# A graph layer on one core: ranks counted from both ends of each block, and the last normalisation shared by three engines in groups of seven

**Trace summary.** The page is one execution under the profiler, slowest core; times in us unless marked ns, Lnnn a source line. Parts: engine busy times, 40 slices in busy tenths (PEclk is TensorE's granted clock), DMA queues, the critical chain, the costliest instruction groups (busy, mean ns, idle before and its releaser), DMA issues.

```text
span 2103.7 us, 52048 instructions
## 1 busy us (share of the span) xinstructions
PE 1806.7 (86%) x15764; PEld 1451.3 (69%) x15764; DVE 1446.7 (69%) x3388; ACT 954.7 (45%) x3767; POOL 1560.1 (74%) x1601
## 2 busy tenths in 40 slices
PE   7877787777889998977789999897989999999794
PEld 5655555445678887855567788785778787888694
DVE  7755555555677777755567787775777687888677
ACT  5644444444444444444444444445444344444335
POOL 4777777777777777777777777777777777777745
PEclk9988878888998999988789999998899899999895
DMA  6633333345555556433355555643566644554462
GB/s 189 164 97 93 104 95 99 101 102 152 142 146 145 157 148 172 112 84 84 85 133 136 153 151 148 161 115 82 151 160 171 176 138 133 151 138 116 114 135 67
DMA packets 317819, 273.49 MB, mean 130 GB/s; under 512 B 134556, under 2 KB 266799, under 8 KB 317659
## 3 DMA queue, kind: packets, MB, share of 16 engines
q1 hardware_dynamic: 250963, 209.08, 39.1%
q0 software_dynamic: 50048, 52.95, 7.9%
q10 hardware_dynamic: 16648, 9.51, 1.7%
HBM read 186.66 MB, written 84.70 MB: 129 GB/s over the span
## 4 chain that ended last, share of the span: by engine, by line
POOL 49%; PE 20%; issue 18%; DMA 5%; DVE 4%; ACT 3%; SPq 1%; POOLq 0%; DVEq 0%; ACTq 0%
POOL scattered_rows L638 48%; PE bank L815 5%; DMA scattered_rows<-rows,slot 4%; PE bank L749 3%; PE bank L836 2%; PE bank L766 2%; PE bank L759 2%; ACT rows L920 1%; PE bank L732 1%; PE bank L716 1%; PE bank L740 1%; DMA win<-in_x 1%; PE bank L747 1%; PE bank L713 1%; ACT sq L989 1%
## 5 line engine op out<-in xcount | busy, mean ns | idle before, releaser
L638 POOL DMA_INDIRECT scattered_rows<-rows,slot x1564 | 1517.0, 970 | 495.2 <-issue 463.4
L1181 DVE TENSOR_REDUCE slot<-bank 128x4 uint32<-128x396 f32 x391 | 221.4, 566 | 456.2 <-DMA scattered_rows<-rows,slot 417.9
L815 PEld LDWEIGHTS bank<-back_all,index_f 128*128 128x128 f32 x3388 | 413.9, 196 | 16.4 <-issue 9.1
L815 PE MATMUL bank<-back_all,index_f 128*128 128x65 f32 x3388 | 410.5, 276 | 6.0 <-DVE acc L1230 6.0
L920 ACT ACTIVATE rows<-rows 128x64 f32<-128x64 f32 x1564 | 411.6, 337 | 0.1
L929 ACT COPY xg<-bank 128x256 f32<-128x256 f32 x391 | 145.9, 373 | 538.2 <-PE bank L759 504.1
L937 ACT COPY edT<-bank 128x256 f32<-128x256 f32 x391 | 143.6, 367 | 509.4 <-PE bank L740 504.0
L713 PE MATMUL bank<-hot,drop_own 128*128 128x396 bf16 x391 | 139.0, 355 | 209.0 <-DVE slot L1181 208.6
L749 PE MATMUL bank<-W2d,h 128*128 128x128 f32 x1564 | 308.5, 325 | 0.0
L766 PE MATMUL bank<-edT,W1d 128*128 128x256 f32 x782 | 281.7, 444 | 3.6 <-ACT edT L937 3.6
L749 PEld LDWEIGHTS bank<-W2d,h 128*128 128x128 f32 x1564 | 228.7, 211 | 53.6 <-issue 14.0
(11 more groups left out here) (128 smaller groups left out, 2694.1 us busy)
## 6 DMA issues: line engine op xcount, KB each, us to landing
ed<-in_edge_attr SPq DMA_DIRECT2D x390, 128.0 KB
rel_all<-relative_dst SPq DMA_DIRECT2D x194, 256.0 KB
back_all<-scattered_rows SPq DMA_DIRECT2D x98, 330.0 KB
scattered_rows<-rows,slot POOLq DMA_INDIRECT x1564
back_all<-scattered_rows SPq DMA_DIRECT2D x49, 264.0 KB, 3.5
win<-in_x SPq DMA_DIRECT2D x391, 32.0 KB
back_all<-scattered_rows SPq DMA_DIRECT2D x49, 198.0 KB, 4.1
scattered_rows<-zero ACTq DMA_DIRECT2D x14, 433.1 KB
```

Of the source, the lines that this page charges most:

```text
L638: nc.gpsimd.indirect_dma_start(out=rows_dram[:, :], out_offset=bass.IndirectOffsetOnAxis(ap=slot[:, v, j:j + 1], axis=0), in_=rows[:, v, j ...
L815: m = pe.matmul(psSums[un.half][:, b * ACC:(b + 1) * ACC], pick0[un.c][:, un.pick, b * CAP[un.c] + k, :], back0[un.c][:, un.v, b, k, 0:ACC ...
L1181: nc.vector.tensor_reduce(slot[:, u, :], psRank[:, 0:J * NBK].rearrange("p (j b) -> p j b", j=J), AX.X, ALU.max).then_inc(slot_ready, 1)
```

**Timings so far.**

| | before |
|---|---|
| median of three runs | 2111.57 us (2110.15 to 2112.99) |
| the profiled execution, its own time | 2106.56 us |
| its span in the profile | 2103.7 us |
| TensorE (PE) busy | 1806.7 us, 86% |
| VectorE (DVE) busy | 1446.7 us, 69% |
| ScalarE (ACT) busy | 954.7 us, 45% |
| GpSimd (POOL) busy | 1560.1 us, 74% |
| first and last scatter start | 21.5 us, 2014.3 us |
| mean granted TensorE clock | 0.907 |

**Reference program.**

```python
hidden_edge_emb = jnp.tanh(edge_emb @ W1 + b1) @ W2 + b2
msg = hidden_atom_emb[edge_list[:, 1]] * hidden_edge_emb      # [:, 1] is dst
attn = jnp.exp(msg @ linear_coef)
dest = edge_list[:, 0]                                        # src
num = jax.ops.segment_sum(msg * attn, dest, num_segments=n)
den = jax.ops.segment_sum(jnp.broadcast_to(attn, msg.shape), dest, num_segments=n)
y = x + jnp.where(den > 0, num / den, num)
out = (y - mean(y)) / sqrt(var(y) + 1e-5)                     # over the 64 features
```

**Change tried.** Of the four rows of a step, rows 0 and 1 now count up from the start of a block's region and rows 2 and 3 count down from its end, with negated matrices; each count product then covers two rows and not four. The cleared stretch lies in the middle of a region, `FULL` is smaller, and `AT_END` goes from 42 to 35. The finishing goes in 13 groups of 7 blocks and one of 4 and of 3. For groups 0, 2, ... 10 ScalarE makes the result as one activation per block from `y`, with `mean * rstd` as bias; for 1, 3, ... 9 GpSimd centres and scales; for 11 and 12 GpSimd centres and VectorE scales; VectorE makes the last two alone. The test for an empty block is one operation instead of two. The constants of parts 1 to 5 are made at step 16.

```diff
-FULL = (400, 432, 304, 208, 112, 32)
+FULL = (384, 384, 288, 160, 96, 0)
...
-         43: ((3, 6, 8, 16),), 44: ((3, 11, 0, 16),), 45: ((3, 11, 0, 16),), 46: ((3, 11, 0, 16),), 47: ((3, 10, 0, 14),),
-         48: ((4, 7, 4, 14),)}
-AT_END = 42
+         43: ((3, 6, 8, 16),), 44: ((3, 12, 0, 16),), 45: ((3, 12, 0, 16),), 46: ((3, 12, 0, 16),), 47: ((3, 7, 0, 9),),
+         48: ((4, 14, 0, 14),)}
+AT_END = 35
...
-    FINISH = [(14 * f, 14, LATE + 2 * f + 1) for f in range(6)] + [(84, 7, LATE + 12), (91, 4, LATE + 13), (95, 3, LATE + 14)]
-    SHARED = 7
+    FINISH = [(7 * f, 7, LATE + f) for f in range(13)] + [(91, 4, LATE + 13), (95, 3, LATE + 14)]
+    SHARED = 13
...
-    ON_VECTOR = (1, 3, 5, 6, 7, 8)
+    ON_VECTOR = (11, 12, 13, 14)
+    ON_SCALAR = (0, 2, 4, 6, 8, 10)
+    ON_POOL = (1, 3, 5, 7, 9)
...
 # TensorE, the counts of the step before
                     pe.matmul(psRank[:, 0:J * NBK], drop_own[:, :], o, start=False, stop=False, skip_group_check=True)
-                    pe.matmul(psRank[:, 0:J * NBK], count_rest[:, :], o, start=False, stop=False, skip_group_check=True)
-                    for j in range(1, J):
-                        m = pe.matmul(rank4[:, 0:j, :], ones_b[:, :], o[:, j:j + 1, :].to_broadcast([P, j, NBK]),
-                                      start=False, stop=False, skip_group_check=True)
+                    for j, rest_ in ((0, count_rest), (2, count_rest_down)):
+                        pe.matmul(rank4[:, j:j + 2, :], rest_[:, :], o[:, j:j + 2, :], start=False, stop=False, skip_group_check=True)
+                    for j, ones in ((0, ones_b), (2, minus_ones)):
+                        m = pe.matmul(rank4[:, j, :], ones[:, :], o[:, j + 1, :], start=False, stop=False, skip_group_check=True)
...
 # TensorE, the ranks of this step
-                    m = pe.matmul(psRank[:, 0:J * NBK], count_own[:, :], o, start=False, stop=False, skip_group_check=True)
-                    for j in range(J - 1):
-                        m = pe.matmul(rank4[:, j + 1:J, :], ones_b[:, :], o[:, j:j + 1, :].to_broadcast([P, J - 1 - j, NBK]),
-                                      start=False, stop=False, skip_group_check=True)
+                    for j, own, ones in ((0, count_own, ones_b), (2, count_own_down, minus_ones)):
+                        pe.matmul(rank4[:, j:j + 2, :], own[:, :], o[:, j:j + 2, :], start=False, stop=False, skip_group_check=True)
+                        m = pe.matmul(rank4[:, j + 1, :], ones[:, :], o[:, j, :], start=False, stop=False, skip_group_check=True)
...
 # GpSimd, the finishing
-                    if f > 0 and f - 1 not in ON_VECTOR:
+                    if f - 1 in ON_POOL:
                         stretch(f - 1)
+                    if f in ON_SCALAR:
+                        continue
...
 # ScalarE
+            def shift(f, again=0):
+                ...
+                for k in range(n):
+                    m = nc.scalar.activation(result(f)[:, k, :], y[q][:, k, :], ACT.Identity, scale=var[:, q, k, :], bias=bias[:, q, k, :])
+                m.then_inc(y_shifted, 1)
...
                     finish(f, again)
+                    if f - 1 in ON_SCALAR:
+                        shift(f - 1, again)
                     if f > 0:
                         send(f - 1, again)
...
 # VectorE
-                nc.vector.tensor_scalar(fix[:, q, 0:n, :], acc[:, b:b + n, D:D + 1], 0.0, None, ALU.is_le).then_inc(fixed, 1)
-                dve.wait_ge(fixed, m + 1)
-                nc.vector.tensor_tensor(fix[:, q, 0:n, :], acc[:, b:b + n, D:D + 1], fix[:, q, 0:n, :], ALU.add).then_inc(den_added, 1)
+                nc.vector.scalar_tensor_tensor(out=fix[:, q, 0:n, :], in0=acc[:, b:b + n, D:D + 1], scalar=0.0, in1=acc[:, b:b + n, D:D + 1],
+                                               op0=ALU.is_le, op1=ALU.add).then_inc(den_added, 1)
...
+                if f in ON_SCALAR:
+                    dve.wait_ge(rstd_ready, m + 1)
+                    nc.vector.tensor_tensor(bias[:, q, 0:n, :], mean[:, q, 0:n, :], var[:, q, 0:n, :], ALU.mult).then_inc(bias_made, 1)
```

More of the change, by code:

```diff
@@ L65, in node_sums_kernel @@
     GREST = NG - 1 - (GT - 1) * P
-    PART = tuple(NB * sum(CAP[:c]) * P for c in range(PARTS))
-    DUMP = NB * sum(CAP) * P
-    ROWS = DUMP + GE + NG * GE
+    GUARD = NG * GE // 2
+    PART = tuple(GUARD + NB * sum(CAP[:c]) * P for c in range(PARTS))
+    DUMP = GUARD + NB * sum(CAP) * P
+    ROWS = DUMP + GE + GUARD
     LAST_WINDOW = N - P
@@ L124, in node_sums_kernel @@
         count_rest = sb("count_rest", [P, P], BF16)
+        count_own_down = sb("count_own_down", [P, P], BF16)
+        count_rest_down = sb("count_rest_down", [P, P], BF16)
+        minus_ones = sb("minus_ones", [P, P], BF16)
         drop_own = sb("drop_own", [P, P], BF16)
@@ L136, in node_sums_kernel @@
         start_i = sb("start_i", [1, PARTS, NBK], I32)
-        start_f = sb("start_f", [1, PARTS, NBK])
+        start_f = sb("start_f", [1, PARTS, 2, NBK])
         zero = sb("zero", [ZP, max(FULL) * ROW // ZP])
@@ L155, in node_sums_kernel @@
         low_f = sb("low_f", [P, T])
-        counts = sb("counts", [1, PARTS, NB])
-        early = sb("early", [1, NB])
+        counts = sb("counts", [1, PARTS, 2, NB])
+        both = sb("both", [1, PARTS, NB])
+        early = sb("early", [1, 2, NB])
         limits = sb("limits", [1, 2 * PARTS + 2])
@@ L217, in node_sums_kernel @@
         mean = sb("mean", [P, YR + 2, 14, 1])
+        bias = sb("bias", [P, YR + 2, 14, 1])
         sq = sb("sq", [P, 14, D])
@@ L326, in node_sums_kernel @@
         sums_ready = sem("sums_ready")
-        fixed = sem("fixed")
         den_ready = sem("den_ready")
@@ L330, in node_sums_kernel @@
         z_scaled = sem("z_scaled")
+        y_shifted = sem("y_shifted")
+        bias_made = sem("bias_made")
         y_added = sem("y_added")
@@ L462, in outs_before, with before @@
             return sum(n for e, n in each if e < f) + again * sum(n for _, n in each)
-        def scaled_before(f, again, vector):
-            kind = [e for e in range(len(FINISH)) if (e in ON_VECTOR) == vector]
+        CENTRED = tuple(f for f in range(SHARED) if f not in ON_SCALAR)
+        def before(f, again, kind):
             return len([e for e in kind if e < f]) + again * len(kind)
@@ L475, in clear_first @@
             rest = (CAP[0] * P - FULL[0]) * ROW // ZP
-            region = rows_dram[0:PART[1], :].rearrange("(b r) f -> b (r f)", b=NB)
-            eng.dma_start(region[b:b + n, FULL[0] * ROW:].rearrange("b (p f) -> p b f", p=ZP),
+            side = FULL[0] // 2 * ROW
+            region = rows_dram[PART[0]:PART[1], :].rearrange("(b r) f -> b (r f)", b=NB)
+            eng.dma_start(region[b:b + n, side:CAP[0] * P * ROW - side].rearrange("b (p f) -> p b f", p=ZP),
                           zero[:, 0:rest].rearrange("p (a f) -> p a f", a=1).to_broadcast([ZP, n, rest])).then_inc(zeroed[0], 16)
         def clear_first_last(eng):
-            region = rows_dram[0:PART[1], :].rearrange("(b r) f -> b (r f)", b=NB)
-            eng.dma_start(region[NB - 1, 0:FULL[0] * ROW].rearrange("(p f) -> p f", p=ZP), zero[:, 0:FULL[0] * ROW // ZP]).then_inc(zeroed[0], 16)
+            side = FULL[0] // 2 * ROW
+            region = rows_dram[PART[0]:PART[1], :].rearrange("(b r) f -> b (r f)", b=NB)
+            for first in (0, CAP[0] * P * ROW - side):
+                eng.dma_start(region[NB - 1, first:first + side].rearrange("(p f) -> p f", p=ZP), zero[:, 0:side // ZP]).then_inc(zeroed[0], 16)
         block_ = ctx.enter_context(nc.Block())
@@ L565, in clear @@
                 rest = (C - FULL[c]) * ROW // ZP
-                sp.dma_start(region[:, FULL[c] * ROW:].rearrange("b (p f) -> p b f", p=ZP),
+                side = FULL[c] // 2 * ROW
+                sp.dma_start(region[:, side:C * ROW - side].rearrange("b (p f) -> p b f", p=ZP),
                              zero[:, 0:rest].rearrange("p (a f) -> p a f", a=1).to_broadcast([ZP, n, rest])).then_inc(zeroed[c], 16)
-                if isinstance(b, int) and b + n == NB:
-                    sp.dma_start(region[n - 1, 0:FULL[c] * ROW].rearrange("(p f) -> p f", p=ZP), zero[:, 0:FULL[c] * ROW // ZP]).then_inc(zeroed[c], 16)
+                if isinstance(b, int) and b + n == NB and side:
+                    for first in (0, C * ROW - side):
+                        sp.dma_start(region[n - 1, first:first + side].rearrange("(p f) -> p f", p=ZP), zero[:, 0:side // ZP]).then_inc(zeroed[c], 16)
             def put(un):
@@ L629, in step @@
                 if isinstance(s, int) and s == 2:
-                    pool.wait_ge(zeroed[0], 16)
+                    pool.wait_ge(zeroed[0], 32)
                 if isinstance(s, int) and s - 2 == EARLY:
-                    pool.wait_ge(zeroed[0], 16 * (CLEARS[0] + 1))
+                    pool.wait_ge(zeroed[0], 16 * (CLEARS[0] + 2))
                 if isinstance(s, int) and s - 2 in STARTS[1:]:
```

(67 more changed lines are left out.)

**After the run.** New time over old: 1.0029, so close to no change.

| | before | after |
|---|---|---|
| median, all runs of both in one comparison | 2106.72 us (2104.34 to 2112.99, 19 runs) | 2113.6 us (2108.69 to 2119.54, 19 runs) |
| ratio | 1 | 1.0029, 95% interval 1.0023 to 1.0036 |
| the profiled execution, its own time / span | 2106.56 / 2103.7 us | 2108.96 / 2107.1 us |
| first and last scatter start | 21.5, 2014.3 us | 20.2, 2013.7 us |
| first product of the part-5 pieces to the end | 2034.7 to 2103.7: 69.0 us | 2030.3 to 2107.1: 76.8 us |

The kernel became 0.29% slower, about 6 us. The profiled execution of the change is among its fastest, so the spans differ by only 3.4 us.

The account below looks back on a forecast made before the run. The prediction took GpSimd's scatters to bound the loop, so only the end could move: 2111.6 us, less 3 us (net) for part-4 pieces and 5 us for the finishing, about 2103.5 us, range 2095 to 2109 us.

Parts of the forecast that it names:

- GpSimd bounds the loop: Loop: 1,564 scatters of 970 ns plus 463.4 us of issue time fill 21.5 to 2015 us; cheaper counting shortens nothing.
- 0.6 us a step: Counting in the loop: 1,584 columns a step instead of 2,376, at 355 ns per 396-column product, gives TensorE this much.
- the 4 us of counting: Last steps: counting time saved there, set with some 6 us of idle time against 13 us of moved units' products.
- Two pairs of pieces less: Part-4 sums after TensorE's last step: 20 pieces, not 24, save 7.0 us; 2.5 and 1.5 us come back, net 3 us.
- a group of seven takes about 4 us on ScalarE: Finishing: 42 more ScalarE activations cost 11 to 14 us, about 4 us per seven-block group; the rate hardly changes.
- the 8.47 us of the prediction: Finishing of the kernel before: the time it was said to take per 14 blocks.
- The rival of the prediction: Finishing: ScalarE limits at 5 us per seven blocks, 13 groups take 65 us, end near 2,117 us; chance of slower 0.08.
- the earlier start and fewer stalls: Finishing: groups of 7 start about 3.5 us earlier; with fewer stalls this was counted as 5 us saved.

**Why the prediction was wrong.**

The prediction said 8 us faster (3 us from the pieces behind the steps, 5 us from the finishing); the kernel became 6 us slower. The main cause is the finishing: with the old finishing put back and all else of the change kept, the kernel took 0.9988 of the time before and not 1.0029, about 9 us less. Most of that is one round of waits between GpSimd and VectorE: with GpSimd's scaling moved one group later and nothing else touched, the kernel took 1.0001 of the time before, 6 us less than the change.

- **That GpSimd bounds the loop, so that cheaper counting shortens nothing there: right.** The last scatter starts at 2013.7 us against 2014.3 us, and TensorE's wait ahead of the counting grew by 48.5 us. What the counting saves was taken too high, though, at 0.6 us a step, from the mean duration of 355 ns that a 396-column product shows (792 columns at that duration would be 0.71 us). On the chain after, at a granted clock of 1.00, the same product holds TensorE for 0.17 us, so 792 columns less are 0.34 us. In the loop this cost the forecast nothing; the 4 us of counting that it set against the moved units in the last steps had the same fault.
- **Two pairs of pieces less, 7.0 us, of which 2.5 us go into the last steps and 1.5 us into the longer limit checks, net 3 us: right in kind, and if anything too low.** In the profiles the pieces took 44.6 us (1990.34 to 2034.91 us) and then 37.3 us (1993.14 to 2030.45 us), 7.3 us less, and the checks 1.9 us more. The steps ended 0.9 us later, but this term is not safe from one pair of profiles, as the same code in other executions ended them up to 12 us later. The medians carry the step: with the seven units alone moved back, the kernel was 4.8 us slower than the change (interval 2 to 8 us).
- **That a group of seven takes about 4 us on ScalarE, so that the rate hardly changes: this step failed.** Fourteen blocks took 9.88 us against 8.27 us before (four groups of 14 from 2043.44 to 2076.52 us; the 8.47 us of the prediction comes from a single one of them). ScalarE's load was sized well: it was busy 7.9 of 10 us, which is 3.9 us a group, and its seven shifts took 2.4 us. But the rate was taken from that load alone, and the order in which the engines wait for each other was not followed. VectorE makes the reciprocal of a group three pieces (of 7 blocks) behind its first step. When a group was two pieces, that was one and a half groups; now it is three groups. GpSimd's code still scales group f-1 right after it has summed group f, and blocks there until the reciprocal comes. VectorE issues that reciprocal just ahead of the mean of group f+1, and that mean needs a sum which GpSimd can begin only after the scaling. So GpSimd idles 2.9 us and then VectorE idles 3.2 us, once in two groups, and all groups of the middle go at this pace.
- **The order is the cause, not a load.** With GpSimd's scaling put one group later and nothing else touched, two groups took 8.2 to 8.4 us and the kernel was 6 us faster than the change. With the odd groups scaled by VectorE, so that GpSimd waits for no reciprocal, it was 6 us faster too, though VectorE had more to do. With 12 us of ScalarE's shifts left out, two groups still took 9.88 us and the kernel took 1.0025 of the time before, which can't be told from the change's 1.0029.
- **The rival of the prediction, that ScalarE becomes the limit at 5 us per seven blocks and the kernel ends near 2,117 us: the pace came (4.94 us), the reason didn't.** It was put down to ScalarE, and ScalarE was not on the turn that set it. The Trainium skill, page "Perfetto Trace Analysis", section "Identifying the Most-Contended Engine", takes the engine with the highest occupancy as the one to optimise first. In the last stretch of the kernel after that is ScalarE, busy 53.7 of 76.8 us. This case's runs don't bear that out here: taking 12 us off it left two groups at 9.88 us. The advice that follows on the page, in "Optimization Strategy", to find the gaps on that engine and the semaphore that ends each, does lead to the cause when it is followed on from engine to engine: ScalarE's squares wait 13.1 us for VectorE's means, and these wait 24.8 us for GpSimd's sums.
- **That the earlier start and fewer stalls bring 5 us: the start came, the gain didn't.** In the last stretch, from the first part-5 product to the end, ScalarE's first squares began after 6.0 us (at 2036.3 us) and not after 10.1 us (at 2044.8 us), 4 us sooner. Yet even with GpSimd's order mended the last stretch took 70.7 us against 69.0 us before, as the chain then stays on ScalarE, busy 9.3 of 10 us. The new sharing takes work off the two engines that had room in it and puts it on the one that becomes the limit.

One repair that looked equal failed: with VectorE's reciprocal placed one turn earlier, the wait for GpSimd fell from 24.8 to 0.8 us, but VectorE then waited 27.1 us for ScalarE's root, and the kernel took 1.0039 of the time before. The late reciprocal had hidden ScalarE's latency; only the consumer could be moved for nothing.

What stays open: what the counting alone brings or costs. With the old finishing the rest of the change brought 2.5 us, and the moved units alone 4.8 us, so nothing is left for the counting, and it may even cost some 2 us; the intervals are too wide to say, and it was not run without the moved units. Open too is the cause of the lower mean granted clock (0.863 against 0.907 in the two profiles), which stayed between 0.857 and 0.874 in the profiles of all six variants.

**What to carry to other kernels.**

When a software pipeline is cut into smaller groups, the distances in it have to be counted again in the new groups, on both sides: a producer placed "three pieces later" and a consumer placed "one group later" were matched at two pieces a group and were not at one. Adding up each engine's load gives a lower bound on the pace; the pace itself comes from the longest round through engines that each issue in a fixed order, so walk one period instruction by instruction before trusting the sum. If a round appears, try to delay the consumer before hurrying the producer, since hurrying it may only move the wait upstream.

**What the runs showed of the hardware.**

The mean granted clock of TensorE fell with the change, from 0.907 to 0.863, and products that were the same in both kernels took longer (the 128x256 products of the first layer went from 444 to 467 ns on average, those of the sums from 276 to 283 ns). TensorE's busy time fell only from 1806.7 to 1749.3 us. The clock stayed down with the old finishing put back (0.868) and with the units moved back (0.857), so what is left is the counting with a third of its columns gone, or the rest of the change in the loop; no run took the counting back alone. The Trainium skill, page "TensorE: Matmul & The Clock Gate", section "Part 1: The HAM clock gate", says that the throttled clock is the default and activity releases it; the two profiles agree, with more idle time ahead of the counting (257.1 against 208.6 us) and the lower mean. What of the slower products is due to the clock was not separated by a run.
